# Other steps for the expert block's up products, gate logits and first output slices beside attention

### What is the reference?

```python
# x: (8, 512, 256) f32; 16 heads of 16; for each batch b of 8
x = x + layernorm(attn(layernorm(x)))          # causal, window of 250 keys, rope
y = layernorm(x)
# the expert layer
x2 = rmsnorm(y + full_attn(y) @ Wo) * norm1_w  # no mask, k and v through 64 columns
g, e = softmax(x2 @ Wg_gate + bg), x2 @ We_gate + be      # 2 groups of 4 experts
w = top2 of softmax(e within the best group) * g          # (rows, 8)
shared = swiglu(x2 @ W_shared_in) @ W_shared_out          # 512 hidden
h = swiglu(x2 @ W1_shared)
routed = sum(h @ W2_experts[k] * w[:, k] for k in range(8))
out = x + layernorm(rmsnorm(x2 + shared + routed) * norm2_w)
```

### Which lines change?

Only lists of steps change; each engine has the same operations as before. `spread(n, a, b)` gives n steps evenly from a to b. Worked out, with LEAD = 28:

| list | before | after |
|---|---|---|
| `LOGITS_AT` | -22, -20, -18, -16 | -23, -20, -17, -14 |
| `HIDDEN_AT`, 16 of the lead | from -24 to 3 | from -24 to 0 |
| `QUIET`, 16 of the body | 6 9 13 16, 20 24 27 31, 34 38 42 45, 49 52 56 60 | 2 5 9 13, 18 21 25 29, 34 37 41 45, 50 53 57 61 |
| `QUIET_OUT`, the first | 4 | 3 |
| `OUT_AT`, 15 spread | from -27 to 2 | from -27 to 1 |
| values weighed, attention 0 (unchanged) | n = 7, 11, 15 of 16, and n = 0 of the next 16 | the same |

The gate work on VectorE and its two exponentials follow the last logits, and so begin two steps later.

```diff
-ROWS_FROM, LOGITS_AT, LAST_OUT_AT = -LEAD, tuple(range(6 - LEAD, 14 - LEAD, 2)), tuple(range(-LEAD, 4 - LEAD))
-
-QUIET = spread(4 * NH, 6, 60)
-QUIET_OUT = [g * UNITS + n for g in range(NGR) for n in ((2, 8, 12) if g else (4, 8, 12))]
-HIDDEN_AT = spread(8 * NH - len(QUIET), 4 - LEAD, 3) + QUIET
+ROWS_FROM, LOGITS_AT, LAST_OUT_AT = -LEAD, tuple(range(5 - LEAD, 17 - LEAD, 3)), tuple(range(-LEAD, 4 - LEAD))
+
+
+QUIET = [g * UNITS + n for g in range(NGR) for n in (2, 5, 9, 13)]
+QUIET_OUT = [g * UNITS + n for g in range(NGR) for n in ((2, 8, 12) if g else (3, 8, 12))]
+HIDDEN_AT = spread(8 * NH - len(QUIET), 4 - LEAD, 0) + QUIET
@@
-OUT_HEADS = {0: ((), (), slices(18, 0, 2), (), slices(18, 2)), 1: ((), slices(7), (), slices(8, 0, 2), slices(8, 2))}
-OUT_AT = [-LEAD] + spread(len(OUT_BESIDE) * NH - len(QUIET_OUT) - 1, 1 - LEAD, 2) + QUIET_OUT
-ACT_LAG, DVE_LAG, HIGH_LAG = 1, 2, 5
+OUT_HEADS = {0: ((), (), slices(18, 0, 2), slices(18, 2, 3), slices(18, 3)), 1: ((), slices(7), (), slices(8, 0, 2), slices(8, 2))}
+OUT_AT = [-LEAD] + spread(len(OUT_BESIDE) * NH - len(QUIET_OUT) - 1, 1 - LEAD, 1) + QUIET_OUT
+ACT_LAG, DVE_LAG, HIGH_LAG = 1, 2, 8
 GATES_FROM = LOGITS_AT[-1] + 2
 GATE_EXPS_AT = (GATES_FROM + 6, GATES_FROM + 12)
```

### What did one profiled run look like?

One profiled execution on the slowest core, in us unless ns is written; L12 is line 12 of the kernel. 1 busy time (PEld: TensorE's weight loads), 2 busy tenths in 40 slices (PEclk: granted clock), 3 DMA queues, 4 the chain that ended last, 5 costly groups with the idle time before them and its releaser, 6 DMA issues.

```text
span 2034.4 us, 28180 instructions
## 1 busy us (share of the span) xinstructions
PE 1877.2 (92%) x9244; PEld 1045.4 (51%) x9244; DVE 1388.0 (68%) x4368; ACT 807.9 (40%) x1730; POOL 377.6 (19%) x669
## 2 busy tenths in 40 slices
PE   6968899999999999999999999999999999999987
PEld 4343454636455363644537355553646546374556
DVE  6457474875868567685877857686686857768367
ACT  3433534254333634335352453325433363533410
POOL 1336023101221013200241012310122101410010
PEclk8576899999999999999999999899999999999999
DMA  3026002201031100401022010221003110220420
GB/s 107 2 76 235 22 22 84 83 7 48 23 135 42 43 21 19 165 7 53 22 95 83 2 53 23 98 80 37 17 22 135 43 43 32 78 90 2 176 83 11
DMA packets 31297, 123.06 MB, mean 60 GB/s; under 512 B 5424, under 2 KB 18352, under 8 KB 26544
## 3 DMA queue, kind: packets, MB, share of 16 engines
q1 hardware_dynamic: 28624, 105.54, 14.2%
q0 software_dynamic: 2528, 15.73, 2.0%
HBM read 101.33 MB, written 18.87 MB: 59 GB/s over the span
## 4 chain that ended last, share of the span: by engine, by line
PE 65%; DVE 25%; issue 5%; ACT 3%; DMA 1%; POOL 0%; SPq 0%; DVEq 0%; ACTq 0%; POOLq 0%
PE fb L843 11%; PE ot L782 11%; PE sm L741 8%; DVE negmax L1196 6%; PE fb L821 5%; PE st L768 5%; PE st L709 3%; PE fb L817 3%; DVE sm L1193 2%; PE fb L839 2%; PE st L725 2%; DVE acc L1394 2%; PE sm L768 2%; PE dn L709 2%; PE dn L794 2%
## 5 line engine op out<-in xcount | busy, mean ns | idle before, releaser
L621 ACT ACTIVATE probs<-st 128x512 f32<-128x512 f32 (+3 forms) x832 | 396.6, 507 | 429.7 <-PE st L768 425.5
L843 PE MATMUL fb<-w_r,h_r 128*128 128x512 f32 x1344 | 395.2, 423 | 0.0
L741 PE MATMUL sm<-k_t,q_t 48*128 48x512 f32 (+3 forms) x864 | 324.3, 457 | 52.7 <-DVE negmax L1193 20.7
L1196 DVE TENSOR_REDUCE negmax<-sm 128x1 f32<-128x512 f32 x416 | 269.4, 685 | 83.9 <-PE sm L741 82.6
L768 PE MATMUL st<-q_t,k_t 64*128 64x512 f32 (+3 forms) x832 | 306.8, 462 | 20.4 <-ACT probs L621 19.6
L741 PEld LDWEIGHTS sm<-k_t,q_t 48*128 48x128 f32 x864 | 147.3, 197 | 311.1 <-DVE negmax L1193 135.8
L843 PEld LDWEIGHTS fb<-w_r,h_r 128*128 128x128 f32 x1344 | 236.5, 192 | 93.8 <-issue 56.2
L1193 DVE CUSTOM_DVE_ANT_0 sm<-sm,mask_qk 128x384 f32<-128x384 f32 (+1 forms) x448 | 203.6, 468 | 109.6 <-PE sm L741 106.8
L782 PE MATMUL ot<-probs,v_s 128*32 128x512 f32 (+3 forms) x2048 | 260.9, 543 | 2.6 <-POOL probs L496 2.6
L455 POOL TENSOR_TENSOR stack<-rot,stack 128x256 fp32r<-128x256 f32 x64 | 50.0, 782 | 1005.2 <-ACT stack L557 1005.2
L768 PEld LDWEIGHTS st<-q_t,k_t 64*128 64x128 f32 x832 | 136.4, 197 | 117.4 <-ACT probs L621 83.6
(11 more groups left out here) (210 smaller groups left out, 2661.4 us busy)
## 6 DMA issues: line engine op xcount, KB each, us to landing
w_r<-w_parts SPq DMA_DIRECT2D x30, 2048.0 KB, 7.9
wup_r<-wup_parts SPq DMA_DIRECT2D x32, 512.0 KB, 4.3
w_parts<-w_r POOLq DMA_DIRECT2D x4, 2048.0 KB, 9.2
x_s<-in_L_attn_query SPq DMA_DIRECT2D x8, 512.0 KB, 4.8
q_t<-rot_b SPq DMA_DIRECT2D x256, 4.0 KB
x_kept<-o_s SPq DMA_DIRECT2D x8, 512.0 KB, 3.0
h_s<-in_L_ffn_W_experts POOLq DMA_DIRECT2D x8, 512.0 KB, 5.1
xa<-x_kept SPq DMA_DIRECT2D x8, 512.0 KB, 3.2
```

What stands on the lines that cost most here:

```text
L621: nc.scalar.activation(probs[:, n % PSLOTS, 0:hi - lo], score_bank(m)[:, 0:hi - lo], ACT.Exp, scale=float(D) ** -0.5).then_inc(s_ex, 1)
L741: mm(max_bank(w, a)[:, 0:hi - lo], q_t[r:r + MROW, b, t * P:(t + 1) * P], k_t[r:r + MROW, b, lo:hi], start=True, stop=True).then_inc(s_sm, 1)
L843: last = mm(fb[q % 2][:, :], h_r[:, h, m, rows], w2_r[:, k % 2, w, m, :], start=(m == 0 and n == 0), stop=(m == NH - 1 and n == 2))
L1196: return v.tensor_reduce(negmax[:, g % 2, n // GH, c:c + 1], max_bank(g * UNITS + n, a)[:, 0:hi - lo], AX.X, ALU.max, negate=True).then_in ...
```

### What were the times without the change?

| what | value |
|---|---|
| median of 3 runs | 2038.05 us (2035.23 to 2042.69) |
| the profiled execution, its own time | 2036.16 us |
| its span in the profile | 2034.4 us |
| TensorE matmul busy | 1877.2 us, 92% |
| VectorE busy | 1388.0 us, 68% |
| ScalarE busy | 807.9 us, 40% |
| GpSimd busy | 377.6 us, 19% |
| mean granted TensorE clock | 0.949 of full |

### What was expected?

The prediction took TensorE to bound attention 0, busy 8.95 to 9.71 us of each 10 us. From 2038 us it took 7 us of saved waits and added 1 us for costs: 2032 us, range 2020 to 2044 us.

### Did it help?

Faster: a run takes 1.1% less time than it did.

| what | before | after |
|---|---|---|
| median | 2037.32 us (4 runs, 2035.23 to 2042.69) | 2017.42 us (4 runs, 2016.47 to 2025.07) |
| ratio to the kernel before | | 0.9893, 95% interval 0.9866 to 0.992 |
| the profiled execution, its span | 2036.16, 2034.4 us | 2025.07, 2023.3 us |
| TensorE, VectorE, ScalarE busy | 1877.2, 1388.0, 807.9 us | 1862.0, 1393.0, 808.6 us |

The account below looks back on a forecast made before the run.

Parts of the forecast that it names:

- Only waits and the granted clock can change: Attention 0, TensorE: no operation added or removed; a third of the 20.7 us wait for VectorE's masked maximum saved, 7 us.
- Slices off the weighing steps even out the body: Attention 0, steps 0 to 36: three up slices (16, 27, 31) leave weighing steps, making steps more even; within the 7 us.
- the chain at 1037 us: Body of attention 0: shown as TensorE working through two long pieces in a row while VectorE runs dry; no own size.
- Steps past 36 gain little: Attention 0 past step 36: no maximum is left there, so little gain; no size of its own.
- The slices beside the heads and beside attention 1 come to nothing: Heads and attention 1: the moved slices there count as nothing on the scale of the sum.
- The packed lead costs 1 us: Lead of attention 0: 16 slices in 24 steps, not 27, beside a busy VectorE; 1 us allowed, including the last block's later product.
- The clock can add to it either way: Whole run: a steadier TensorE might be spared one low-clock stretch or meet another, about 7 us each; not in the sum.

### Why was the prediction wrong?

**The main cause of the outcome.** The kernel took 2017.42 us in place of 2037.32, 20 us less. About 12 us of it are shorter stages at full clock, read from the traces: the tail of the masked attention, from its last maximum product at step 35 to its last scores (-0.96 us per batch), its body up to there (-0.81) and the heads of the next batch (-0.72), against a longer lead (+0.35) and a longer body of attention 1 (+0.32). The other 8 us go with a granted clock that was higher on the mean, 0.9515 in place of 0.9467 over the runs, which answers to about 6 us (an estimate, from 1.27 us per 0.001 over 38 runs of the kernel before). In batches 2 to 7 of the profiled executions, stretches at the lower of the two levels, 1.2 of 2.4 GHz, cost 18.9 us before and 8.2 us after.

**"Only waits and the granted clock can change": the premise that failed.** The prediction looked for the gain in TensorE's recorded wait for VectorE's masked maximum, 20.7 us, and took a third, 7 us, as saved. The wait grew to 31.9 us; the time left from stretches in which TensorE counted as busy. The same eight matmuls of one weighing went from 1.35 to 0.78 us without an idle row before or after.

**"Slices off the weighing steps even out the body": borne out in part, near in size by luck.** The body became shorter by 0.81 us in each of 7 batches, 5.7 us, near the 7 us. Behind the same first four up steps, the new later steps (from 18 on) made the part from step 17 to the last maximum 0.5 us shorter than the old ones, 16.37 in place of 16.88 us, or 3.5 us in seven batches; that part holds two of the three old slices that shared a step with a weighing. But in the change as a whole it took 16.87 us before and 16.80 after. The gain lies in steps 0 to 16, 15.08 to 14.33 us, where one slice of 0.9 us fewer stands, as it went to the lead; the sum had no term for that. No run at full clock parts this slice from the new first four steps, so how much of the 0.81 us each gave stays open. The prediction also misread the chain at 1037 us by which it showed a collision: its slice of 2.01 us, from 1038.20 on, ran at a granted clock of 0.50, and at full clock such a slice takes 1.06 us. The stretch in the kernel before:

```profile
1037.30:1040.70 3.40, 3.40 (x12) 0.82 (x8) 0.87 (x6) 0.28 (x1) 0.41 (x1) 0.50 0.00 0
```

**"Steps past 36 gain little": the term of the stages that failed most.** The tail was the largest of their gains, 0.96 us per batch or 6.7 us. With the later copy of the high parts alone the tail went from 19.61 to 18.96 us, since the copy had stood on ScalarE between two exponentials that scores and a weighing waited for; the new up steps did the rest, mostly at one weighing that no longer ran in two halves (1.35 to 0.78 us). The prediction did not mention that copy at all, though its lag is a number in the diff.

**"The slices beside the heads and beside attention 1 come to nothing": wrong in both halves.** With one output slice moved in the heads alone, that stretch went from 35.60 to 34.89 us, 4 us over six batches; with the output steps alone attention 1's body went from 34.18 to 34.50 us, a loss of 2.2 us over seven.

**The packed lead costs 1 us: low at full clock, and blind to its danger.** The lead took 0.35 us more per batch, 2.5 us. But in the kernel before, the packed lead with its logit steps, and nothing else of the change, gave 2058.99 us, 22 us slower. The up slices then end at step 0 and begin again at step 6. Three kernels were measured with that empty place (this one, and the changed kernel with all sixteen or with the first four up steps of the body put back); in all 21 of their masked bodies of batches 1 to 7 the granted clock fell to the lower level 3 to 6 us behind step 0. In the four with slices at 1, 3 and 6 (the kernel before, and it with one other part of the change) it fell there in 3 of 28, and in the changed kernel, with slices at 0, 2 and 5, in none of 7. Between 1.3 and 3.9 us behind step 0 TensorE was busy for 1.65 to 1.74 of 2.60 us in the first group (once 1.96, where the clock had already fallen at 3.1), for 2.58 to 2.60 in the second and for 2.37 to 2.45 in the changed kernel. The change holds the remedy in the same diff: its first slice at step 2. With only the first four of the sixteen steps put back, the changed kernel took 2041.25 us, 24 us more. That the places of the slices decide it is shown; that the thinner work of TensorE is the reason is read from the traces, and the 3 of 28 show that it is not the only one.

**"The clock can add to it either way": the right term, given the size zero.** It came to some 6 to 8 us. Its price was wrong too: the body and tail with the granted 0.81 and 0.51 were counted as 7 us lost and took 4.9 us over the medians. In the seven masked bodies of batches 1 to 7 the clock fell near step 31 in four of the kernel before, and there in none of the two kernels that have the new steps from 18 on; just before two of those falls TensorE was busy for 83% of the time, so the cause there is not as plain as in the empty place, and no run isolated it. In the changed kernel one masked body lost 4.6 us by a fall 18 us behind step 0, after 3.3 us in which TensorE was busy for 2.18. Near the start of attention 1's body the clock fell now and then in every kernel, whatever the steps. The Trainium skill says of the clock, in "TensorE: Matmul & The Clock Gate", What's actually happening, that "the default state is throttled, and activity releases the throttle"; by that rule, the kernels with the empty place agree, with 1.00 falling to 0.50 right behind the thinned stretch.

**What stays open.** The changed kernel has four runs, and the parts run alone have intervals of about 0.5% that hold zero; their sizes above rest on stages in the traces, not on totals. The clock's part is not shown by the traces as a whole: its 18.9 and 8.2 us are one execution each, three kernels with one part of the change lost 12.4, 15.4 and 25.0 us in the same batches, and the first two batches of the changed kernel's profiled execution, the slowest of its four, took 12 us longer than before, 10 of them where the change moves nothing. So the clock's 6 to 8 us rest on four runs, and how much of them the change brought and how much was chance is open.

### What carries over to other kernels?

Cut the trace at the starts of matmuls into stages, keep those at full clock, and compare medians: parts of 0.3 us per batch can be read there while the whole run wanders by 10 us. Filler work for TensorE had two jobs here, filling waits and keeping the clock up, and one place of six steps without filler cost 22 and 24 us in two comparisons, and 42 us where all sixteen old steps stood behind it. Before a chain of waits is read as a collision, look at the granted clock of that stretch. A weighing in column parts of the array should be placed where all its parts are ready, as half-ready parts cost their overlap without any idle row.

### What did the runs show of the hardware?

The granted clock stood at 1.00 or 0.50; a stretch with a value between them holds both. A fall did not need an idle TensorE: it was busy for 1.65 to 1.74 of 2.60 us ahead of 20 of the 21 falls behind step 0, with VectorE busy for all of it in the three stretches printed. The same eight matmuls of a weighing took 0.78 us with all four heads side by side and 1.35 us as two halves.
